# Edge tiles of 124 rows instead of 128 in a graph network's three gather passes

**Trace summary.** The page is one execution under the profiler, slowest core; times in us unless marked ns, Lnnn a source line. Parts: engine busy times, 40 slices in busy tenths (PEclk is TensorE's granted clock), DMA queues, the critical chain, the costliest instruction groups (busy, mean ns, idle before and its releaser), DMA issues. The chain is left out here.

```text
span 13738.9 us, 139130 instructions
## 1 busy us (share of the span) xinstructions
PE 8401.4 (61%) x27852; PEld 4182.4 (30%) x27852; DVE 4473.5 (33%) x11474; ACT 1799.8 (13%) x3705; POOL 9938.3 (72%) x9707
## 2 busy tenths in 40 slices
PE   5788878878888745555555555544555555555554
PEld 3444444444444432222222222222222222222222
DVE  4777777777777650000000000011000000000003
ACT  2333333333333320000000000000000000000001
POOL 2777777777777627777777777765777777777773
PEclk9999999999999865555555555555555555555555
DMA  5555555555555532222222222223222222222222
GB/s 163 153 154 154 153 154 154 153 154 154 154 154 154 138 116 57 57 57 57 57 57 57 57 57 57 57 62 85 57 57 57 57 57 57 57 57 57 57 57 67
DMA packets 973352, 1282.41 MB, mean 93 GB/s; under 512 B 385677, under 2 KB 759331, under 8 KB 972963
## 3 DMA queue, kind: packets, MB, share of 16 engines
q0 software_dynamic: 361984, 953.78, 26.6%
q1 hardware_dynamic: 400808, 192.95, 5.1%
q10 hardware_dynamic: 210528, 135.35, 3.4%
HBM read 1166.92 MB, written 114.23 MB: 93 GB/s over the span
## 5 line engine op out<-in xcount | busy, mean ns | idle before, releaser
L746 POOL DMA_INDIRECT conv_rows<-conv_table,conv_idx x6464 | 6431.7, 995 | 2406.6 <-issue 1969.6
L758 PE MATMUL conv_ps_sum<-conv_rows,conv_onehot 128*64 128x128 f32 x12928 | 4426.6, 446 | 4017.5 <-DMA conv_rows<-conv_table,conv_idx 3965.9
L453 POOL DMA_INDIRECT msg_rows<-table,msg_idx x3232 | 3503.3, 1084 | 988.6 <-issue 840.9
L758 PEld LDWEIGHTS conv_ps_sum<-conv_rows,conv_onehot 128*64 128x64 f32 x12928 | 1860.9, 204 | 6582.8 <-DMA conv_rows<-conv_table,conv_idx 5928.6
L385 DVE TENSOR_TENSOR conv_window<-conv_window,conv_ps_sum 64x128 f32<-64x128 f32 x808 | 225.8, 280 | 7706.2 <-PE conv_ps_sum L758 7706.2
L469 PE MATMUL msg_ps_e<-wm,msg_ea_t 128*128 128x288 f32 x6464 | 2071.4, 456 | 887.5 <-DVE msg_rows L508 869.3
L469 PEld LDWEIGHTS msg_ps_e<-wm,msg_ea_t 128*128 128x128 f32 x6464 | 1188.6, 201 | 1709.7 <-DVE msg_rows L508 1320.6
L481 PE MATMUL msg_ps_sum<-msg_hid,msg_onehot 128*64 128x257 f32 x6464 | 1649.6, 399 | 11.9 <-ACT msg_hid L684 11.9
L508 DVE TENSOR_TENSOR msg_rows<-msg_rows,msg_ps_e 128x576 f32<-128x576 f32 x1616 | 1211.3, 750 | 1109.4 <-DMA msg_rows<-table,msg_idx 1006.4
L1210 ACT ACTIVATE cols<-bn_ps_c,colc 128x896 f32 (+1 forms) x28 | 28.2, 1008 | 8548.6 <-PE bn_ps_c L1202 8548.6
L481 PEld LDWEIGHTS msg_ps_sum<-msg_hid,msg_onehot 128*64 128x64 f32 x6464 | 849.4, 142 | 786.6 <-issue 393.1
(11 more groups left out here) (158 smaller groups left out, 1793.9 us busy)
## 6 DMA issues: line engine op xcount, KB each, us to landing
conv_rows<-conv_table,conv_idx POOLq DMA_INDIRECT x6464, 2.5
msg_ea_t<-in_ea_t SPq DMA_DIRECT2D x404, 128.0 KB
msg_ea_n<-in_ea_n SPq DMA_DIRECT2D x404, 128.0 KB
msg_rows<-table,msg_idx POOLq DMA_INDIRECT x3232, 3.2
msg_window<-acc ACTq DMA_DIRECT2D x404, 64.2 KB
acc<-msg_window ACTq DMA_DIRECT2D x404, 64.2 KB
conv_window<-acc ACTq DMA_DIRECT2D x808, 32.0 KB
acc<-conv_window ACTq DMA_DIRECT2D x808, 32.0 KB
```

The lines of the kernel that those rows point to most:

```text
L453: nc.gpsimd.indirect_dma_start(rows[:, k, t, :], None, m["table"], bass.IndirectOffsetOnAxis(idx[:, k * TG + t:k * TG + t + 1], axis=0)).t ...
L746: nc.gpsimd.indirect_dma_start(rows[:, k, t, :], None, m["conv_table"][layer], bass.IndirectOffsetOnAxis(idx[:, k * TG + t:k * TG + t + 1] ...
L758: last = nc.tensor.matmul(ps_sum[k % 2][0:WIN, 0:D], onehot[:, k % 2, t, :], rows[:, k, t, :], start=(t == 0), stop=(t == TG - 1))
```

**Starting point.**

- time, median of 3 runs: 13740.92 us (13737.36 to 13745.97)
- span of the profiled execution: 13738.9 us
- GpSimd (POOL) busy: 9938.3 us, 72%
- TensorE (PE) busy: 8401.4 us, 61%
- VectorE (DVE) busy: 4473.5 us, 33%
- ScalarE (ACT) busy: 1799.8 us, 13%
- software DMA queue (the gathers): 953.78 MB, 26.6% of 16 engines

**Reference program.**

```python
# layer 0: messages with edge features
msg_in = concatenate([x[row], edge_attr], axis=-1)          # 128 + 32 features
h = gelu(layernorm(msg_in @ W1 + b1, g1, be1))              # 256 wide
agg = segment_sum(h @ W2 + b2, col, num_segments=12500)
u = gelu(layernorm(concatenate([x, agg], -1) @ Wu + bu, gu, beu))
x = layernorm(x + (u + x))
# layer 1: two graph convolutions
for W, b, g, be in ((W0, b0, g0, be0), (W1, b1, g1, be1)):
    h = x_or_h @ W
    h = segment_sum(h[src] * norm[:, None], dst, 12500) + b
    h = relu(batchnorm(h, g, be))
x = layernorm(x + (h + residual))
```

**Patch.** A tile has 124 edges, so a group has 992 and there are 416 groups. All edge tiles, index loads and PSUM tiles of the three passes have 124 partitions. The transposed edge features `ea_t` keep 128 partitions and have 124 columns a tile. Ring, loops and order of the work are the same.

```diff
+EP = 124
-GE = TG * P
+GE = TG * EP
-        dst_cols = sb("dst_cols", [P, sh.G, TG], I32)
+        dst_cols = sb("dst_cols", [EP, sh.G, TG], I32)
...
# message_pass
-        idx = sb("msg_idx", [P, RING * TG], I32)
-        ea_t = sb("msg_ea_t", [P, RING, CHUNK, P])
-        ea_n = sb("msg_ea_n", [P, RING, TG, ED])
-        rows = sb("msg_rows", [P, RING, TG, TR])
+        idx = sb("msg_idx", [EP, RING * TG], I32)
+        ea_t = sb("msg_ea_t", [P, RING, CHUNK, EP])
+        ea_n = sb("msg_ea_n", [EP, RING, TG, ED])
+        rows = sb("msg_rows", [EP, RING, TG, TR])
...
-        hid = sb("msg_hid", [P, RING, TG, HC])
-        onehot = sb("msg_onehot", [P, RING, TG, WIN])
-        ps_e = ctx.enter_context(nc.psum_tensor("msg_ps_e", [P, 2, CHUNK, 512], F32))
+        hid = sb("msg_hid", [EP, RING, TG, HC])
+        onehot = sb("msg_onehot", [EP, RING, TG, WIN])
+        ps_e = ctx.enter_context(nc.psum_tensor("msg_ps_e", [EP, 2, CHUNK, 512], F32))
...
-                             a["src"][bass.ds(s * P, P), :]).then_inc(edges_in[k], 16)
+                             a["src"][bass.ds(s * EP, EP), :]).then_inc(edges_in[k], 16)
-                sp.dma_start(ea_n[:, k, :, :], a["ea_n"][bass.ds(s * P, P), :].rearrange("p (t d) -> p t d", t=TG)
+                sp.dma_start(ea_n[:, k, :, :], a["ea_n"][bass.ds(s * EP, EP), :].rearrange("p (t d) -> p t d", t=TG)
...
# conv_pass
-        idx = ctx.enter_context(nc.sbuf_tensor(f"{name}_idx", [P, RING * TG], I32))
-        rows = ctx.enter_context(nc.sbuf_tensor(f"{name}_rows", [P, RING, TG, D], F32))
-        onehot = ctx.enter_context(nc.sbuf_tensor(f"{name}_onehot", [P, 2, TG, WIN], F32))
+        idx = ctx.enter_context(nc.sbuf_tensor(f"{name}_idx", [EP, RING * TG], I32))
+        rows = ctx.enter_context(nc.sbuf_tensor(f"{name}_rows", [EP, RING, TG, D], F32))
+        onehot = ctx.enter_context(nc.sbuf_tensor(f"{name}_onehot", [EP, 2, TG, WIN], F32))
...
# lay_out
-        "in_src": c(src.reshape(g * P, TG)),
+        "in_src": c(src.reshape(g * EP, TG)),
...
-        "in_ea_t": c(ea.reshape(g, P, TG // QK, QK, ED).transpose(0, 3, 4, 2, 1).reshape(g * P, TG // QK * P)),
+        "in_ea_t": c(ea.reshape(g, EP, TG // QK, QK, ED).transpose(0, 3, 4, 2, 1).reshape(g * P, TG // QK * EP)),
```

More of the change, by code:

```diff
@@ L262, in _ @@
             link(nc.vector.tensor_reduce(m["rounds"][:, :], need_row[:, :], AX.X, ALU.max))
-            link(nc.vector.tensor_tensor(m["place_first"][:, :, :], dst_cols[:, :, :],
-                                         low_b[:, :, None].broadcast_to([P, sh.G, TG]), ALU.subtract))
+            link(nc.vector.tensor_tensor(m["place_first"][0:EP, :, :], dst_cols[:, :, :],
+                                         low_b[0:EP, :, None].broadcast_to([EP, sh.G, TG]), ALU.subtract))
         @block.tensor
@@ L397, in sb @@
             return ctx.enter_context(nc.sbuf_tensor(name, shape, dt))
-        idx = sb("msg_idx", [P, RING * TG], I32)
-        ea_t = sb("msg_ea_t", [P, RING, CHUNK, P])
-        ea_n = sb("msg_ea_n", [P, RING, TG, ED])
-        rows = sb("msg_rows", [P, RING, TG, TR])
[L403 to L411, removed]
-        hid = sb("msg_hid", [P, RING, TG, HC])
-        onehot = sb("msg_onehot", [P, RING, TG, WIN])
-        ps_e = ctx.enter_context(nc.psum_tensor("msg_ps_e", [P, 2, CHUNK, 512], F32))
+        idx = sb("msg_idx", [EP, RING * TG], I32)
+        ea_t = sb("msg_ea_t", [P, RING, CHUNK, EP])
+        ea_n = sb("msg_ea_n", [EP, RING, TG, ED])
+        rows = sb("msg_rows", [EP, RING, TG, TR])
+        prod = sb("msg_prod", [EP, TG, ED])
+        dot = sb("msg_dot", [EP, 2, TG])
+        var = sb("msg_var", [EP, 2, TG])
+        half = sb("msg_half", [EP, 2, TG])
+        guess = sb("msg_guess", [EP, 2, TG], I32)
+        shifted = sb("msg_shifted", [EP, 2, TG], I32)
+        root = sb("msg_root", [EP, 2, 2, TG])
+        work = sb("msg_work", [EP, 2, TG])
+        rstd = sb("msg_rstd", [EP, 2, TG])
+        hid = sb("msg_hid", [EP, RING, TG, HC])
+        onehot = sb("msg_onehot", [EP, RING, TG, WIN])
+        ps_e = ctx.enter_context(nc.psum_tensor("msg_ps_e", [EP, 2, CHUNK, 512], F32))
         ps_sum = [ctx.enter_context(nc.psum_tensor(f"msg_ps_sum{k}", [P, 512], F32)) for k in range(2)]
@@ L561, in place @@
                 dve.wait_ge(summed, s + 1)
-                nc.vector.tensor_tensor(onehot[:, k, :, :], m["iota"][:, None, :].broadcast_to([P, TG, WIN]),
-                                        m["place"][:, bass.ds(s * TG, TG)][:, :, None].broadcast_to([P, TG, WIN]),
+                nc.vector.tensor_tensor(onehot[:, k, :, :], m["iota"][0:EP, None, :].broadcast_to([EP, TG, WIN]),
+                                        m["place"][0:EP, bass.ds(s * TG, TG)][:, :, None].broadcast_to([EP, TG, WIN]),
                                         ALU.is_equal).then_inc(placed, 1)
@@ L572, in scale @@
                     out=hid[:, k, t, 0:H], in0=rows[:, k, t, 0:H], scalar=rstd[:, k % 2, t:t + 1],
-                    in1=m["be1b"][:, :], op0=ALU.mult, op1=ALU.add)
+                    in1=m["be1b"][0:EP, :], op0=ALU.mult, op1=ALU.add)
                 if t % CHUNK == CHUNK - 1:
@@ L580, in shift @@
                 h = hid[:, k, c * CHUNK:(c + 1) * CHUNK, 0:H]
-                nc.vector.tensor_tensor(h, h, m["be1b"][:, None, :].broadcast_to([P, CHUNK, H]), ALU.add).then_inc(
+                nc.vector.tensor_tensor(h, h, m["be1b"][0:EP, None, :].broadcast_to([EP, CHUNK, H]), ALU.add).then_inc(
                     scaled, 1)
@@ L735, in step @@
                 carry(sp, m["went"][2])
-                sp.dma_start(idx[:, k * TG:(k + 1) * TG], a["src"][bass.ds(s * P, P), :]).then_inc(idx_in[k], 16)
+                sp.dma_start(idx[:, k * TG:(k + 1) * TG], a["src"][bass.ds(s * EP, EP), :]).then_inc(idx_in[k], 16)
             ring_steps(sp, sh.G, step)
@@ L768, in step @@
                 wait_for(dve, summed, s - 1)
-                nc.vector.tensor_tensor(onehot[:, k % 2, :, :], m["iota"][:, None, :].broadcast_to([P, TG, WIN]),
-                                        m["place"][:, bass.ds(s * TG, TG)][:, :, None].broadcast_to([P, TG, WIN]),
+                nc.vector.tensor_tensor(onehot[:, k % 2, :, :], m["iota"][0:EP, None, :].broadcast_to([EP, TG, WIN]),
+                                        m["place"][0:EP, bass.ds(s * TG, TG)][:, :, None].broadcast_to([EP, TG, WIN]),
                                         ALU.is_equal).then_inc(placed, 1)
@@ L1363, in build @@
             "bub": sb("bub", [P, D]), "gub": sb("gub", [P, D]), "beub": sb("beub", [P, D]),
-            "place_first": sb("place_first", [P, sh.G, TG]), "place": sb("place", [P, sh.G * TG]),
+            "place_first": sb("place_first", [EP, sh.G, TG]), "place": sb("place", [EP, sh.G * TG]),
             "low_first": sb("low_first", [1, sh.G], I32), "low": sb("low", [1, sh.G], I32),
@@ L1412, in lay_out @@
     return g, {
-        "in_src": c(src.reshape(g * P, TG)),
+        "in_src": c(src.reshape(g * EP, TG)),
         "in_dst_rows": c(dst.reshape(g // RING, RING, GE)),
-        "in_dst_cols": c(dst.reshape(g, P, TG).transpose(1, 0, 2)),
-        "in_ea_n": c(ea.reshape(g * P, TG * ED)),
-        "in_ea_t": c(ea.reshape(g, P, TG // QK, QK, ED).transpose(0, 3, 4, 2, 1).reshape(g * P, TG // QK * P)),
+        "in_dst_cols": c(dst.reshape(g, EP, TG).transpose(1, 0, 2)),
+        "in_ea_n": c(ea.reshape(g * EP, TG * ED)),
+        "in_ea_t": c(ea.reshape(g, EP, TG // QK, QK, ED).transpose(0, 3, 4, 2, 1).reshape(g * P, TG // QK * EP)),
         "in_xt": c(xp.T),
```

**Effect.** Change in run time: +24.9%.

| | before | after |
|---|---|---|
| time, median of 3 runs | 13740.92 us | 17159.81 us (17153.71 to 17170.95) |
| ratio | | 1.249, 95% interval 1.2472 to 1.2507 |
| span of the profiled execution | 13738.9 us | 17151.9 us |
| GpSimd busy | 9938.3 us, 72% | 13313.1 us, 78% |
| TensorE busy | 8401.4 us, 61% | 9013.4 us, 53% |

What follows compares the result with a forecast made beforehand. The prediction took GpSimd's issuing of indirect gathers to bound the three passes. 12 x (11.1 + 2 x 10.4) = 383 us more gave 14,124 us, taken as 14,110 us for slightly shorter calls; range 13,800 to 14,650 us.

Steps and rivals of the forecast that it cites:

- A call costs nearly what it did: Indirect gathers of all three passes: a call of 124 rows costs about one of 128, allowing some nanoseconds less.
- 12 more groups cost 383 us: Three gather passes: 12 more groups each, at 11.1 us in the message pass and 10.4 us in each conv pass.
- GpSimd's issuing bounds the passes; the other engines are not the limit: Three gather passes: GpSimd issues calls one after another, with 0.3 us issue gaps; TensorE, VectorE and transfers keep spare time.
- The uneven split as slow side: Gathers: 124 rows (4 x 31) do not split evenly over 16 DMA engines; chance 0.12 for both forms together.
- The first, always the same four engines: Gather transfers on four fixed engines: message pass needs 19 us a group, about 17,500 us in all.
- the ring of four groups: Gather transfers on four engines, 1.0 and 2.4 us each: hidden by the ring if the four change from call to call.
- The second form: Gather issue: a call takes longer to write with an uneven split; no size given, chance 0.12 together with the first form.
- Faster, if a call goes by rows and by the queues it serves: Gather calls: strictly by rows about 13,740 us; with 0.1 us less from fewer queues about 12,740 us; faster 0.20.

**Why the prediction was wrong.**

The forecast was 14,110 us with a range up to 14,650 us; the kernel took 17,160 us.

**The main cause.** GpSimd needs longer to issue a gather of 124 rows than one of 128: 1.290 us against 0.947 us (medians), and it issues 9,984 of them one after another with nothing to hide them. With the gathers alone put back to 128 rows the changed kernel took 13,918 us; with nothing but its gathers reduced to 124 rows the kernel before took 16,831 us. So over 3,000 of the 3,419 us come from the length of the call.

**Why the call is longer.** The DMA records of a conv gather show how its rows are split: 128 rows are 16 packets of 8 rows, 124 rows are 12 packets of 8 and 4 of 7, which is 4 engines with 31 rows each. The call goes by that depth, the rows in the fullest engine's queue, and not by its rows: with nothing but the row count of the gathers changed, 62 rows (2 x 31) took 1.276 us, 68 rows (4 x 17) 1.107 us, 88 rows (11 x 8) 0.982 us. Tiles of 120 rows (15 x 8) in the changed kernel took 0.986 us a call and 14,886 us in all. From 8 to 17 to 31 rows deep that is some 13 ns a row; 23 rows are about 0.30 us, and a step of 0.035 us for a split over fewer than 16 engines makes up the 0.34 us. Why depth counts is open in part. The DMA records also show small packets, 12 x 31 items of 4 bytes in a call of 124 rows, and at all five uneven row counts (62, 68, 88, 120, 124) they fill the other engines up to the depth of the fullest. So depth and the total of items, 16 times the depth, rise together, and the issuing work may go by that total; no run took the fillers away.

The Trainium skill, "DMA: Bandwidth & Descriptors", section "Why a DMA increments its semaphore by 16 and not by 1", says that a transfer takes the largest number of engines up to 16 that divides the slowest dimension of both sides. This case agrees: the packets of 124, 120, 88, 68 and 62 rows fit 4, 15, 11, 4 and 2 engines. The same section of the Trainium skill says that for the software queue fewer than 16 are consecutive ones from a round-robin cursor. That they change from call to call fits this case, as worked out below; that they are consecutive no run here shows.

**"A call costs nearly what it did."** This is the step that failed, and it carried the sum. It was read from calls with 512 and 1,280 bytes a row, which differ little (their medians, 947 and 949 ns, not at all). This shows only that bytes do not matter. The row count was not varied in that trace, as the prediction itself noted; and still the sum was built on it with a few nanoseconds less a call, where the call took 343 ns more.

**"12 more groups cost 383 us."** With full gathers and 416 groups the cost over the kernel before was 13,918 - 13,748 = 170 us. The direction holds and the size was less than half of it. The conv passes kept 10.4 us a group. The message pass quickened from 11.1 to 10.7 us a group, which gave back some 170 us, mostly because fewer of its calls were stretched (mean call 1,033 ns, 1,084 before; the time above the median fell by 148 us, most of it in calls beside VectorE's writes of `msg_hid`). Another 45 us went outside the passes, mostly ahead of the first gather: there VectorE waited 85.7 us for the load of the destination columns before and 39.9 us with the new tiles. Why the message pass's calls meet VectorE's work less, and why that load comes sooner, stays open.

**"GpSimd's issuing bounds the passes; the other engines are not the limit."** Held. After the change the gaps before the calls are still 0.3 us of issue, the other engines wait more, and the account of calls and gaps gives 3,458 us beside 3,413 us of the span.

**The uneven split as slow side.** The prediction saw that 124 is 4 x 31 and gave it two forms. The first, always the same four engines, would have needed 19 us a group in the message pass and about 17,500 us in all. The time came close to that number for another reason: the message pass ran at 13.7 us a group, with GpSimd issuing and not waiting for data, and the conv passes, which by that form would have stayed at 10.4 us a group, slowed to 12.8. A gather of the message pass holds the 16 engines for 10.1 us in sum (37.7% of 16 engines in 100 us, over 60 calls). About 1.2 of these go to the small packets (112 of some 11 ns), so four fixed engines would have needed 8 x 8.9/4 = 18 us a group, an estimate. As a group took 13.7 us, the four engines must change from call to call, and the longer landing (2.5 to 3.7 us, 3.2 to 5.3 us) is hidden by the ring of four groups, as forecast. The second form, a call that takes longer to write with an uneven split, is what happened. It had been given no price and, together with the first, a chance of 0.12, and the range stopped short of both.

**"Faster, if a call goes by rows and by the queues it serves."** The call does go by its split, in the other direction: fewer queues make each deeper, and the deepest sets the call.

**What to carry to other kernels.**

Where indirect gathers are issued back to back, choose the row count of a call by how it divides over the 16 DMA engines: here 128 rows cost 0.947 us, 120 cost 0.986 and 124 cost 1.290, so four rows less made a call a third longer. A trace in which all calls have one row count says nothing about another one; before such a change, count the packets of one call and ask how many engines its rows divide over, and let the range include a longer call. An issuing engine that never waits passes every nanosecond of its call to the end: 0.3 us on 10,000 calls are 3 ms.

**What the runs showed of the hardware that was not expected.**

- The time of a gather call follows the depth of its fullest queue (or the total of items, which goes with it), about 13 ns a row: 0.982 us at 8 deep over 11 engines, 1.107 us at 17 deep, 1.276 and 1.291 us at 31 deep. Half the rows and bytes at equal depth save 15 ns.
- Fewer than 16 engines cost a step of 0.035 to 0.04 us even at equal depth (0.947 us at 16 x 8; 0.982 at 11 x 8; 0.986 at 15 x 8).
- A gather of 124 rows made 80 packets in a conv pass against 32 at 128 rows, 48 of them of 28 or 32 bytes; yet the queue's share of the engines per call hardly rose (4.0 to 4.4 engine-us).
